# Side blocks spread over four row blocks, some of their fp8 tiles made by ScalarE

## The diff under test

Twenty-five side blocks instead of thirteen. Phase 1 keeps the sides of rows 2 to 8 (column 0). Rows 9 and 10 get columns 0 and 1 in phase 2, rows 11 and 12 columns 0 to 2 in phase 3, rows 13 and 14 columns 0 to 3 in phase 4, at the places of `SIDE_PLACES`; their own phases are shorter by as many blocks. A row's sums stay in one pair of banks over its columns and are copied out after the last of them. In phases 2 and 3 the side and `both` blocks are made fp8 by ScalarE (`make_f8`) instead of VectorE; ScalarE counts them in the tail, where VectorE counts their ones (`check_side`). The sides of phases 1 and 4 are counted at once. So 44 blocks are loaded again in the tail, as before. The wait of SyncE for the last store moves behind the branch on the flag. The diff, with the context cut:

```diff
 SIDE_ROWS = tuple(range(2, RB - 1))
+SIDES_IN = {1: SIDE_ROWS[:7], 2: SIDE_ROWS[7:9], 3: SIDE_ROWS[9:11], 4: SIDE_ROWS[11:]}
+SIDE_COLUMNS = {n: range(phase) for phase, rows in SIDES_IN.items() for n in rows}
+SIDE_PLACES = {2: ((0.12, 9, 0), (0.55, 9, 1), (0.65, 10, 0), (0.85, 10, 1)),
+               3: ((0.12, 11, 0), (0.3, 11, 1), (0.55, 11, 2), (0.65, 12, 0), (0.77, 12, 1), (0.9, 12, 2)),
+               4: ((0.1, 13, 0), (0.3, 13, 1), (0.45, 13, 2), (0.6, 13, 3),
+                   (0.68, 14, 0), (0.77, 14, 1), (0.86, 14, 2), (0.95, 14, 3))}
 SIDES_FROM = 3
...
 LATE_ROWS = (2, 3)
-LATE_KINDS = ("side",)
 LATE_SLOTS = 4
...
                (4, 11, 1, (3,)), (4, 14, 2, (3,)), (5, 3, 3, (3,)), (5, 11, 1, (4,)), (5, 14, 2, (4,)),
-               (6, 3, 3, (4,)), (6, 11, 1, (5,)), (6, 14, 2, (5,)), (7, 3, 3, (5,)), (7, 7, 4, (4, 5)),
+               (6, 3, 3, (4,)), (6, 11, 1, (5,)), (6, 14, 2, (5,)), (7, 4, 3, (5,)), (7, 7, 4, (4, 5)),
                (8, 3, 5, (5,)), (8, 11, 2, (6, 7)), (9, 5, 3, (6, 7)), (10, 5, 4, (6, 7))]
...
     runs = [[c for c in (2 * g, 2 * g + 1) if c >= row] for g in range(row // 2, GR)]
-    known = list(range(1 if row in SIDE_ROWS else 0, row))
+    known = list(range(len(SIDE_COLUMNS.get(row, ())), row))
     if row == 1 and SIDE_ROWS:
         order = [(1, c, kind_of(1, c)) for run in runs for c in run]
-        sides = [(n, 0, "side") for n in SIDE_ROWS]
-        mixed = order[:SIDES_FROM]
-        for k in range(max(len(order) - SIDES_FROM, len(sides))):
-            mixed += sides[k:k + 1] + order[SIDES_FROM + k:SIDES_FROM + 1 + k]
+        sides = [(n, 0, "side") for n in SIDES_IN[1]]
+        step = (len(order) - SIDES_FROM) / len(sides)
+        placed = [(k, v) for k, v in enumerate(order)]
+        placed += [(SIDES_FROM - 0.5 + k * step, v) for k, v in enumerate(sides)]
+        mixed = [v for _, v in sorted(placed)]
         return mixed + [(1, 0, "both")]
...
     placed += [((k + 0.6) / len(more), 2, k, [v]) for k, v in enumerate(more)]
+    placed += [(at, 3, n, [(n, c, "side")]) for at, n, c in SIDE_PLACES.get(row, ())]
     return [v for _, _, _, vs in sorted(placed) for v in vs]
...
+def made_by_scalar(v):
+    return v.kind in ("side", "both") and v.phase in LATE_ROWS
 def counted_late(v):
-    return v.kind in LATE_KINDS or v.kind in ("pack", "lone") and v.row in (0,) + LATE_ROWS
+    return made_by_scalar(v) or v.kind in ("pack", "lone") and v.row in (0,) + LATE_ROWS
...
 LATE_OF = [i for i, v in enumerate(VISITS) if counted_late(v)]
+CHECKED = [i for i in LATE_OF if made_by_scalar(VISITS[i])]
+OTHERS = [i for i in LATE_OF if i not in CHECKED]
+LATE_OF = [i for _, i in sorted([((k + 0.5) / len(CHECKED), i) for k, i in enumerate(CHECKED)] +
+                                [((k + 0.5) / len(OTHERS), i) for k, i in enumerate(OTHERS)])]
 VISITS += [Visit(RB, at, VISITS[i].row, VISITS[i].c, "count") for at, i in enumerate(LATE_OF)]
...
 COUNTED = [not counted_late(v) and (v.row > 0 and v.kind != "first" or v.kind in ("again", "count")) for v in VISITS]
-VECTOR_TOOK = running(v.kind != "count" for v in VISITS)
-SCALAR_TOOK = running(COUNTED)
-USED = VECTOR_TOOK
+BY_SCALAR = [v.kind != "count" and made_by_scalar(v) for v in VISITS]
+VECTOR_TOOK = running(v.kind != "count" and not a for v, a in zip(VISITS, BY_SCALAR))
+SCALAR_TOOK = running(a or counted for a, counted in zip(BY_SCALAR, COUNTED))
+USED = running(v.kind != "count" for v in VISITS)
 F8_SLOT = [(u - 1) % F8_SLOTS for u in USED]
...
 SIDES = [i for i, v in enumerate(VISITS) if v.kind == "side"]
+SIDE_ENDS = [i for i in SIDES if VISITS[i].c == SIDE_COLUMNS[VISITS[i].row][-1]]
...
 DIRECT = len(COUNT_COLUMN)
+CHECKS = running(i >= MAIN and LATE_OF[i - MAIN] in CHECKED for i in range(len(VISITS)))
 COUNT_COLUMN.update({MAIN + k: COUNT_COLUMN[i] for k, i in enumerate(LATE_OF) if i in COUNT_COLUMN})
...
-TAKES = [i for i, v in enumerate(VISITS) if v.kind != "count"]
+TAKES = [i for i, v in enumerate(VISITS) if v.kind != "count" and not BY_SCALAR[i]]
 TAKE_AFTER = {i: j for i, j in zip(TAKES, TAKES[1:])}
...
 PACK_STEP = {step: k for k, step in enumerate(PACK_STEPS)}
+def folded_by(i):
+    v = VISITS[i]
+    if v.kind == "pack":
+        return PACK_STEP[INDEX[v.row, v.c | 1, "pack"], 4] + 1
+    return PACK_STEP[TAKE_AFTER[i], 3] + 1 if v.kind == "lone" else 0
...
+        def side_banks(n):
+            phase = len(SIDE_COLUMNS[SIDE_ROWS[n]])
+            if phase == 1:
+                return bank_first[0] if n % 2 else bank_again, bank_unit[n % 2]
+            return bank_again, bank_both[(phase + 1) % 2]
         block = ctx.enter_context(nc.Block())
...
-                    if VISITS[before].kind != "count":
+                    if VISITS[before].kind != "count" and not BY_SCALAR[before]:
                         sp.wait_ge(vector_took, VECTOR_TOOK[before])
-                    if COUNTED[before]:
+                    if BY_SCALAR[before] or COUNTED[before]:
                         sp.wait_ge(scalar_took, SCALAR_TOOK[before])
+                    if before >= MAIN and CHECKS[before]:
+                        sp.wait_ge(side_checked, CHECKS[before])
                 sp.dma_start(loaded(i), adj[v.row, v.c]).then_inc(chunk_loaded[LOAD_SLOT[i]], 16)
...
                 sp.dma_start(tiles(out_v, rb), tiles(x_all, rb)).then_inc(out_stored, 16)
-            sp.wait_ge(out_stored, 16 * (RB + 1))
             sp.wait_ge(flag_ready, 1)
...
             with sp.If(general == 1):
+                sp.wait_ge(out_stored, 16 * (RB + 1))
                 for i in range(X_LOADS):
...
                         sp.dma_start(g_h, x_v).then_inc(g_x_reloaded, 16)
+            sp.wait_ge(out_stored, 16 * (RB + 1))
...
-                n, row = SIDES.index(i), VISITS[i].row
+                row = VISITS[i].row
+                n = SIDE_ROWS.index(row)
                 sc.wait_ge(side_first, n + 1)
-                nc.scalar.activation(parked(row), in_halves((bank_first[0] if n % 2 else bank_again)[:, :]),
+                nc.scalar.activation(parked(row), in_halves(side_banks(n)[0][:, :]),
                                      ACT.Copy, scale=UNSCALE).then_inc(side_parked, 1)
                 sc.wait_ge(visit_used, USED[i])
-                nc.scalar.activation(acc[:, row, :], bank_unit[n % 2][:, :], ACT.Copy, scale=UNSCALE)\
+                nc.scalar.activation(acc[:, row, :], side_banks(n)[1][:, :], ACT.Copy, scale=UNSCALE)\
                   .then_inc(side_copied, 1)
+            def make_f8(i):
+                sc.wait_ge(visit_used, USED[i] - F8_SLOTS)
+                folded = folded_by(USED.index(USED[i] - F8_SLOTS))
+                if folded:
+                    sc.wait_ge(pack_steps, folded)
+                sc.wait_ge(chunk_loaded[LOAD_SLOT[i]], LOADED[i])
+                nc.scalar.activation(f8ring[:, F8_SLOT[i], :], loaded(i), ACT.Copy, scale=ONE8,
+                                     saturate=False).then_inc(scalar_took, 1)
...
                     copy_x1_sums(v.phase - 1)
-                if COUNTED[i]:
+                if BY_SCALAR[i]:
+                    make_f8(i)
+                elif COUNTED[i]:
                     count(i)
-                if i - 2 in SIDES:
+                if i - 2 in SIDE_ENDS:
                     if i - 2 == SIDES[0]:
...
                     ve.wait_ge(visit_used, USED[i] - F8_SLOTS)
+                    folded = folded_by(USED.index(USED[i] - F8_SLOTS))
+                    if folded:
+                        ve.wait_ge(pack_steps, folded)
                 ve.wait_ge(chunk_loaded[LOAD_SLOT[i]], LOADED[i])
                 to, word = f8ring[:, F8_SLOT[i], :], loaded(i)
-                if i in COUNT_COLUMN:
+                if i in COUNT_COLUMN and i not in CHECKED:
                     k = COUNT_COLUMN[i]
...
                                             saturate=False).then_inc(vector_took, 1)
+            def check_side(i):
+                if CHECKS[i] > 1:
+                    ve.wait_ge(side_checked, CHECKS[i] - 1)
+                else:
+                    ve.wait_ge(pack_steps, len(PACK_STEPS))
+                ve.wait_ge(chunk_loaded[LOAD_SLOT[i]], LOADED[i])
+                k = COUNT_COLUMN[i]
+                nc.vector.scalar_tensor_tensor(out=folded[:, :].bitcast(f8), in0=loaded(i), scalar=1.0,
+                                               in1=code.broadcast_to([P, CHUNK]),
+                                               op0=ALU.is_equal, op1=ALU.mult, saturate=False,
+                                               accum_out=ones_direct[:, k:k + 1]).then_inc(side_checked, 1)
...
             for i, v in enumerate(VISITS[:MAIN]):
-                take(i)
+                if not BY_SCALAR[i]:
+                    take(i)
                 if i in PACK_3_AT:
...
+            def check_sides(t, i):
+                own = [k for k in range(LATE_BY[t - 1] if t else 0, LATE_BY[t]) if LATE_OF[k] in CHECKED]
+                last = i == len(TAIL_ITEMS[t + 1][1]) - 1
```

(50 more changed lines are left out.)

## The program it belongs to

```python
h = jnp.maximum(_layernorm(x, axis=-1), 0.0)   # x: 8192 x 128, f32
neigh1 = adj @ h                               # adj: 8192 x 8192 of 0.0 and 1.0, f32, 256 MB
x1 = swish(neigh1 @ W + b)                     # W: 128 x 128
neigh2 = adj @ x1
x2 = swish(neigh2 @ W + b)
out = x + x2
```

## Baseline

| | |
|---|---|
| measured, three runs | 971.1 us (970.57 to 971.28) |
| profiled execution | 969.36 us, span 967.6 us |
| TensorE busy | 923.3 us (95%), 4354 matmuls recorded |
| VectorE, ScalarE busy | 736.6 us (76%), 621.9 us (64%) |
| moved by DMA | 340.73 MB, 352 GB/s over the span, 421 GB/s from 48 to 216 us |
| VectorE, one block to fp8 | 1221 ns, with its ones counted 2287 ns |
| VectorE from 760 to 968 us | busy 85.13 of 208 us |
| ScalarE, 60 to 145 us, reading the accumulators of L520 | 28 x 193 ns |
| ScalarE, 60 to 145 us, copies to `x1_parts` and `acc` (L497, L500) | 26 x 597 ns |

### Its profile

One profiled execution on the slowest core, in us unless ns is written; L12 is line 12 of the kernel. 1 busy time (PEld: TensorE's weight loads), 2 busy tenths in 40 slices (PEclk: granted clock), 3 DMA queues, 4 the chain that ended last, 5 costly groups with the idle time before them and its releaser, 6 DMA issues.

```text
span 967.6 us, 12426 instructions
## 1 busy us (share of the span) xinstructions
PE 923.3 (95%) x4354; PEld 431.9 (45%) x4354; DVE 736.6 (76%) x1254; ACT 621.9 (64%) x903; POOL 0.2 (0%) x4
## 2 busy tenths in 40 slices
PE   2879999998999999999999999999999999999997
PEld 0334443444444444444444444444444444545554
DVE  7988889999999988978878798877878533343455
ACT  6946641159798885949586878585848246785711
POOL 0000000000000000000000000000000000000000
PEclk9899999999999999999999999999999999999999
DMA  9999999999999998989899989898989495998601
GB/s 380 400 420 421 421 421 420 422 420 415 386 404 400 408 385 326 395 309 376 317 391 329 413 352 396 323 396 335 374 309 345 195 379 209 422 410 339 245 23 57
DMA packets 48449, 340.73 MB, mean 352 GB/s; under 512 B 5376, under 2 KB 5888, under 8 KB 7808
## 3 DMA queue, kind: packets, MB, share of 16 engines
q1 hardware_dynamic: 48384, 339.89, 88.1%
HBM read 335.68 MB, written 4.19 MB: 351 GB/s over the span
## 4 chain that ended last, share of the span: by engine, by line
PE 82%; DMA 9%; DVE 7%; issue 1%; ACT 0%; DVEq 0%; SPq 0%
PE bank_first L1007 34%; PE bank_unit L1044 21%; PE bank_both L1014 19%; DMA adj_ring<-adj_dram 7%; DVE f_ring L698 2%; PE bank_again L1014 2%; PE bank_z L982 2%; DMA x_parts<-adj_dram 2%; PE bank_unit L1034 1%; DVE unpacked L653 1%; DVE f_ring L693 1%; DVE folded L715 1%; PE bank_again L1034 1%; PE bank_first L1034 1%; PE bank_first L982 1%
## 5 line engine op out<-in xcount | busy, mean ns | idle before, releaser
L1007 PE MATMUL bank_first<-f_ring,h_parts 128*128 128x512 fp8e4 x1944 | 502.7, 383 | 35.4 <-DVE h_parts L681 21.6
L693 DVE SCALAR_TENSOR_TENSOR f_ring<-adj_ring,columns 128x2048 fp8e4<-128x2048 f32 x140 | 318.3, 2287 | 36.5 <-PE bank_both L1014 26.9
L1007 PEld LDWEIGHTS bank_first<-f_ring,h_parts 128*128 128x128 f16 x1944 | 190.2, 99 | 270.5 <-issue 25.5
L512 ACT ACTIVATE signs<-adj_ring 128x2048 uint8<-128x2048 uint32 x126 | 239.9, 1904 | 75.4 <-DMA adj_ring<-adj_dram 74.2
L1014 PE MATMUL bank_both<-f_ring,x_parts 128*128 128x512 fp8e4 x856 | 255.5, 380 | 0.0
L1044 PE MATMUL bank_unit<-unpacked,x_parts 128*128 128x512 fp8e4 x992 | 219.7, 379 | 0.0
L520 ACT ACTIVATE signs<-adj_ring 128x1024 uint8<-128x1024 uint32 x172 | 192.1, 1120 | 12.7 <-DMA adj_ring<-adj_dram 10.8
L698 DVE TENSOR_SCALAR f_ring<-adj_ring 128x2048 fp8e4<-128x2048 f32 x122 | 148.2, 1221 | 24.2 <-PE bank_both L1014 12.8
L1044 PEld LDWEIGHTS bank_unit<-unpacked,x_parts 128*128 128x128 f16 x992 | 97.0, 98 | 113.7
L748 DVE TENSOR_SCALAR unpacked<-packed 128x128 uint32<-128x128 uint32 (+1 forms) x340 | 61.9, 253 | 88.9 <-PE bank_unit L1044 88.9
L1014 PEld LDWEIGHTS bank_both<-f_ring,x_parts 128*128 128x128 f16 x856 | 83.9, 98 | 101.7 <-issue 1.2
(11 more groups left out here) (76 smaller groups left out, 355.1 us busy)
## 6 DMA issues: line engine op xcount, KB each, us to landing
adj_ring<-adj_dram SPq DMA_DIRECT2D x262, 1024.0 KB, 8.4
h_parts<-adj_dram SPq DMA_DIRECT2D x44, 1024.0 KB, 7.5
x_parts<-adj_dram SPq DMA_DIRECT2D x6, 1024.0 KB, 24.2
acc<-x_dram SPq DMA_DIRECT2D x4, 1024.0 KB, 10.0
adj_ring<-x_dram SPq DMA_DIRECT2D x1, 4096.0 KB, 12.1
out_dram<-adj_ring SPq DMA_DIRECT2D x15, 256.0 KB, 2.0
out_dram<-adj_ring SPq DMA_DIRECT2D x2, 128.0 KB, 1.8
w_sb<-w_dram SPq DMA_DIRECT2D x1, 64.0 KB, 20.4
```

The costliest lines, as they stand in the source:

```text
L512: nc.scalar.activation(signs[:, SCALAR_TOOK[i] % 2, :], words, ACT.Sign, accum_out=filled_direct[:, k:k + 1]).then_inc(scalar_took, 1)
L693: nc.vector.scalar_tensor_tensor(out=to, in0=word, scalar=1.0, in1=code.broadcast_to([P, CHUNK]), op0=ALU.is_equal, op1=ALU.mult, saturate ...
L1007: last = nc.tensor.matmul(bank_first[v.row % 2][:, :], part[:, v.c * TPC + t, :], adj_tile, start=i == FIRST_OF[v.row] and t == 0 and part ...
```

## Forecast, written ahead of the run

Loading was taken to bound the kernel from about 110 to 240 us. Winning 8 to 12 us there, less 5 to 10 in phase 1, moved phase 4's end forward 3 to 5 us: 966.5 us, range 961 to 972.

## Measured

Slower: a run takes 1.0% more time than it did.

The kernel takes 980.06 us after the change (five runs, 979.62 to 981.51) and 971.1 us before (969.71 to 971.38): a ratio of 1.0102, 95% interval 1.0090 to 1.0113. It became slower by 9 us. The profiled execution after took 981.25 us, span 979.5 us, and the one before 969.36 us, span 967.6 us; they lie at opposite ends of their runs, so the traces are 11.9 us apart.

The account below looks back on a forecast made before the run.

Parts of the forecast that it names:

- The step that failed: Tail: the 13 checks VectorE takes over, 2.3 us each, fit where it was busy 85 of 208 us.
- Spreading the sides over phases 2 to 4: Main loop, phases 2 to 4: all become TensorE-bound, so idle time goes; some 8 to 12 us can be won.
- ScalarE's counts in phase 1: Phase 1: ScalarE also counts seven sides, holds the five ring slots, and phase 1 loses 5 to 10 us.
- ScalarE's 66: Phase 1: ScalarE's packed counts, other counts, copies, sums and swish make 66 us, against 57 us of loads.
- The way to the other side that was named: Phases 1 and 4: ScalarE falls behind, TensorE waits for fp8 tiles and side copies; near 974 us; slower at all: 0.18.

Follow-up runs that it names:

- run 341: Not a follow-up run: the count of matmuls TensorE ran from 72 to 144 us in the kernel before the change, against 317 after.

## Afterwards

### Why the prediction was wrong

The forecast was 966.5 us and faster; the kernel took 980.06 us and is 1.0102 (1.0090 to 1.0113) times as slow as before.

**The main cause.** The blocks that ScalarE makes fp8 in phases 2 and 3 are checked by VectorE in the tail, and those thirteen checks cost about 15 us: with the checks left out the kernel took 964.66 us. They cost it by the waits that they close into a circle, not by VectorE's time. The tail, from the last product of the main loop to the last whole row's product, took 181.1 us before and 196.0 us after the change. With thirteen checks of the same length that read another buffer, so that no load waited for them and they for no load, the kernel took 964.22 us. With checks cut to a sixteenth of their length, but still holding the four slots of the late loads, it took 970.77 us. The tail was 181.1 us in the first two of these runs and 186.7 us in the third. So 6 us come from the waits alone, and 9 us from the checks' length within those waits.

The circle is this. SyncE may not load a late block until the block four loads earlier is counted and, if it is one of the thirteen, checked (92.4 us of waiting in its queue). ScalarE counts the late blocks in order ahead of each row's swish, so a late load delays the swish. VectorE waits in order for that swish in the residual sum, which adds x to it (50.0 us instead of 13.2), and behind the residual stand the next unpacking, which TensorE needs, and the next check, which SyncE needs. TensorE waited 10.1 us in the tail, where it had waited nowhere; 3.4 us more are two groups of matmuls behind such waits that ran at a lower granted clock, 0.96 on the mean from 840 to 925 us where it had been 1.00.

**The step that failed.** The forecast had the 13 checks, 2.3 us each, "fit into a tail where it was busy 85 of 208 us", it being VectorE, and so put their cost at nothing. The sum of busy times was right, and 30 us more on VectorE did fit where they stood free. What it left out is that a check also became a condition of a load, in queues that hold each other's next work; that cost 15 us. The Trainium skill, in "Perfetto Trace Analysis", section "Identifying the Most-Contended Engine", says to find the bottleneck engine by occupancy, and takes it as the measure for VectorE. That measure doesn't tell these two kernels apart: from 775 to 972 us VectorE was busy 107.3 us in the kernel whose checks read another buffer and 104.3 us after the change, nearly the same, and the two kernels are 15.8 us apart. The skill's page "TensorE: Matmul & The Clock Gate" lists in its opening table a strict first-in-first-out queue for ScalarE and VectorE, and the trace agrees: the unpacking at 868.2 us started only when the residual sum ahead of it was through, for which VectorE had stood idle for 6.9 us, though the buffer that it writes was free from about 863.2 us (an estimate: the 32 matmuls that read it began at 856.3 us and take 0.216 us each).

**The main loop: right in size, wrong in one reason.** Spreading the sides over phases 2 to 4 was to win 8 to 12 us of idle time there, and ScalarE's counts in phase 1 were to take 5 to 10 us back. The main loop did end 4.5 us earlier, and from 144 to 240 us TensorE ran 457 matmuls instead of 407, 10.8 us of work at 0.216 us each. But ScalarE took nothing: with the seven sides of phase 1 not counted the kernel took 965.26 us against 964.66 us, with the main loop ending at the same 774.3 us, though ScalarE's load fell from 12 to about 8.5 of 12 us. What limits the gain is loading, as far as the rows show it: with fewer sides phase 1 has 53 us of matmuls for 57 us of loads, the loads ran at 420 GB/s throughout, and phase 1 took TensorE 59 us and not ScalarE's 66. TensorE ran 317 matmuls from 72 to 144 us, where it had run 341, which is 5.2 us. That the loss in phase 1 came out at the low end of its forecast is therefore luck.

**Not foreseen: VectorE couldn't have made these tiles in time.** With all tiles made by VectorE, and so no checks in the tail, the kernel took 967.81 us, 0.9993 (0.9983 to 1.0002) of before: the main loop ended at 779.1 us instead of 774.3, and TensorE, which waited for VectorE's side blocks, ran 91 matmuls from 120 to 144 us instead of 104. The gain and the loss of the change have the same origin, the tiles of ScalarE.

**The way to the other side that was named** was ScalarE falling behind in phases 1 and 4 while TensorE waits for its tiles, 974 us. ScalarE didn't hold up TensorE there: the waits of TensorE for its fp8 tiles are 1.2 us in all. ScalarE was held up in the tail, by late loads. What the moved branch does to the end stays open: put back, in the kernel where VectorE makes all tiles, it took 969.11 us instead of 967.81, with intervals that overlap.

### What to carry to other kernels

When work moves to an engine with free time, draw the waits that come with it, not only its length: ask which buffer it holds, what stands ahead of it in its engine's order, and whether that in turn waits for what the buffer lets through. Thirteen checks of 2.3 us, each a condition of a load through a ring of four slots, cost 15 us; the same checks reading data that nobody waits for cost nothing. And an engine that was busy all the time (ScalarE in phase 1) bounded nothing here, where the loads that feed it ran at 420 GB/s with or without its counts.

### What the runs showed that was not expected

A conversion of a whole block by ScalarE costs as much as a count: 1908 ns for 128x2048 to fp8, where the count takes 1903 and VectorE's plain conversion 1221 ns. TensorE's granted clock fell after some of its gaps in the tail, to a mean of 0.79 from 914 to 922 us (between its levels of 2.4 and 1.2 GHz): after the gap of 2.5 us that ended at 913.2 us, 24 matmuls took 6.87 us instead of 5.18, 1.7 us beyond the gap itself. After the gap of 2.4 us that ended at 892.4 us nothing of the kind was seen, and after a gap of 2.0 us in the kernel with the shortened checks it was (32 matmuls in 8.75 us instead of 7.07, granted clock 0.83 from 886 to 896 us), so the length of the gap alone doesn't tell. A dip of the same kind, 0.90 of the full clock from 144 to 168 us, followed TensorE's waits for VectorE's tiles where VectorE made them all.
